# Another order of routing and shared-expert work where attention meets the first feed-forward layer

## The chip, the cores and the metric

The kernel runs on one core of one Trainium2 chip. The metric is the device time of one execution, in microseconds. The core has five engines with their own instruction queues: TensorE (PE, matmuls; its weight loads are PEld), VectorE (DVE), ScalarE (ACT), GpSimd (POOL) and SyncE (SP). An engine works through its queue strictly in the order in which it is written; engines wait for one another by semaphores.

## The reference, cut to what matters

Four batches of 512 tokens with 128 channels pass four layers, each with a residual: attention with 16 heads, a mixture-of-experts layer, a retention layer, and the same mixture-of-experts layer again. The change lies where the attention ends and the first mixture-of-experts layer begins:

```
x = x + attn_a(layernorm(x))
xn = layernorm(x)
scores = xn @ router                       # 8 experts
top 2 of the scores; gates = sigmoid(score) at these two, 0 elsewhere
for each expert e: mid = (xn*gate) @ w_in[e];  sw = (xn*gate) @ w_swiglu[e]
                   out += (silu(mid) * sw) @ w_out[e]
shared = (silu(xn @ w_in_shared) * (xn @ w_swiglu_shared)) @ w_out_shared
x = x + out + shared
```

Only the two chosen experts contribute for a token, so the kernel gathers each expert's tokens into tiles of 128 rows and computes only those.

## The kernel before

Everything is fp32 unless a row says bf16. Batches are counted 0 to 3 (the fourth is batch 3); a batch is four tiles of 128 tokens.

**Attention.** 16 steps, s = 0 to 15: four heads of one batch each; s = 4b + g. A step handles its heads in two pairs p = 0, 1. PE makes scores (L814), ACT their exponentials (L910), POOL masks them (L950) and adds two blocks of sums for each head (`add_two`, L957). DVE finishes those sums (`sums(s, g)`, L995 and L998), inverts the denominators and scales the output (`norm(s, p)`: L981, L983, L985, L990). PE multiplies by values (`average`, L826), sums the denominators (`denominators`, L838, one bank, so it waits until the `norm` before it has read that bank at L981) and projects (`project`, L848) once `norm` is done. After the last `project` of a batch DVE adds it to x (`add`, L1004).

**Routing a batch** is a chain over engines: statistics (`route_stats_dve`, L249 to L254), a power on POOL (L258), normalised rows (`route_normalise_dve`, L241), transposition on PE (`route_turn_pe`, L381), copy on ACT (`route_turned_act`, L420), router scores on PE (`route_score_pe`, L392), copy on ACT (`route_scored_act`, L425), both picks on DVE (`route_pick_dve`, L303 to L326; part 0 the first pick, part 1 the second with the counts), running counts on PE (`route_count_pe`, L404 to L415), copy on ACT (`route_counted_act`, L451), slots on DVE (`route_slots_dve`, L338 to L347); beside it gates and gated rows on ACT (`route_gates_act`, L434 and L436; `route_rows_act`, L444). Then POOL writes the rows to DRAM with eight indirect DMAs for each batch, each of 128 rows (`scatter_pool`, L464). Routing of batches 0 to 2 lies inside the attention of the next batch; batch 3's lies in the meeting.

**The meeting** (`meet_pe`, `meet_act`, `meet_dve`, with f = 0 for the first mixture layer). The order on each engine is written out by hand. Between the routing of batch 3 stands the shared expert: for each batch b and half c `shared_mid` (L1081, L1082: four 128x512 matmul pieces), `shared_silu` (L1090), `shared_hide` (L1099), then `shared_down` (L1109, 16 pieces) and `shared_add` (L1116). Mids alternate between two pairs of banks and wait for the `hide` two before. POOL in this stretch does the power for batch 3 and the last 16 indirect DMAs, batch 2's eight and then batch 3's.

**Units.** `route_map_dve` (L352 to L374) says which expert each of 40 tiles belongs to. Then SP waits until all scatters have landed, loads tiles one after another, and PE transposes (L1293), multiplies (L1301, eight pieces, and L1309). DVE copies half of each expert's weights first (L1401) and the transposed tile (L1384). The loop over units, the retention layer and the second mixture layer follow.

Of the kernel before, what the change touches and what calls it, by code (L numbers as in the profile page):

```python
# [6 lines left out]
def hybrid_block_kernel(nc: bass.Bass, x_in: bass.AP, w_qk: bass.AP, w_qk_rows: bass.AP, fold: bass.AP,  # L7
# [12 lines left out]
    B, T, D = x_in.shape  # L20
# [35 lines left out]
    with ctx:  # L56
# [361 lines left out]
        def route_turned_act(act, f, b, wide):  # L418
            act.wait_ge(S["x_turned"], f * B + b + 1)
            nc.scalar.activation(turned_of[f][b], wide[:, 0:T], ACT.Copy).then_inc(S["x_copied"], 1)  # L420
# [432 lines left out]
        TURN_A, TURN_B, SMALL = bank[6], bank[3], bank[4]  # L853

        def attn_pe(pe):
            te = nc.tensor
            pe.wait_ge(S["loads_late"], 7 * 16)
            turn(te, 0)
            keep_clock(1)
            for c in range(3):  # L860
                scores(pe, te, 0, 0, c)
            for s in range(STEPS):
                b, g = s // NG, s % NG
                if s < STEPS - 1:
                    pe.wait_ge(S["operands"], s + 1)
                    if b > 0 and g == 3:
                        pe.wait_ge(S["sc_out"], b)
                    elif b > 1 and g == 0:
                        pe.wait_ge(S["cnt_out"], b - 1)
                    turn(te, s + 1)  # L870
                if s == 0:
                    keep_clock(2)
                scores(pe, te, s, 1, 0)
                average(pe, te, s, 0, (0,))
                scores(pe, te, s, 1, 1)
                average(pe, te, s, 0, (1,))
                scores(pe, te, s, 1, 2)
                average(pe, te, s, 0, (2, 3))
                denominators(pe, te, s, 0)
                if s > 0:  # L880
                    project(pe, te, s - 1, 1)
                if s < STEPS - 1:
                    scores(pe, te, s + 1, 0, 0)
                average(pe, te, s, 1, (0,))
                if s < STEPS - 1:
                    scores(pe, te, s + 1, 0, 1)
                if b > 0 and g == 2:
                    route_turn_pe(pe, 0, b - 1, TURN_A)
                average(pe, te, s, 1, (1,))
                if s < STEPS - 1:  # L890
                    scores(pe, te, s + 1, 0, 2)
                average(pe, te, s, 1, (2, 3))
                if b > 0 and g == 2:
                    route_score_pe(pe, 0, b - 1, TURN_A)
                denominators(pe, te, s, 1)
                if b > 0 and g == 3:
                    route_count_pe(pe, 0, b - 1, TURN_A)
                project(pe, te, s, 0)
            project(pe, te, STEPS - 1, 1)

        def attn_act(act):
            se = nc.scalar
# [72 lines left out]
        def attn_dve(dve):  # L975
            dve.sem_inc(S["normed"], 2)
            turned_den, den_inv = oflat[:, 0:T], oflat[:, T:2 * T]

            def norm(s, p, first=False):
                dve.wait_ge(S["denned"], 2 * s + p + 1)  # L980
                ve.transpose(turned_den, DNB[:, :]).then_inc(S["den_used"], 1)  # L981
                ve.drain()
                ve.reciprocal(rec[:, :], turned_den.rearrange("p (j c) -> p j c", c=32)[:, :, 0])  # L983
                ve.drain()
                ve.transpose(den_inv.rearrange("p (j c) -> p j c", c=32),  # L985
                             rec[:, :].rearrange("p (j c) -> p j c", c=1).to_broadcast([P, T // 32, 32]))
                ve.drain()
                if not first:
                    dve.wait_ge(S["outed"], 2 * s + p - 1)
                ve.tensor_tensor(ot[:, p, :], OB[p][:, :], den_inv, ALU.mult).then_inc(S["normed"], 1)  # L990
                ve.drain()

            def sums(s, g):
                dve.wait_ge(S["summed"], HG * s + g + 1)
                ve.tensor_tensor(first_two[:, g, P:3 * P], first_two[:, g, P:3 * P],  # L995
                                 probs[:, g, BLK[2]:BLK[2] + 2 * P], ALU.add)
                ve.drain()
                ve.tensor_tensor(first_two[:, g, 2 * P:3 * P], first_two[:, g, 2 * P:3 * P],  # L998
                                 probs[:, g, BLK[3]:BLK[3] + P], ALU.add).then_inc(S["all_summed"], 1)

            def add(b):
                dve.wait_ge(S["outed"], 2 * NG * (b + 1))
                xs_ = x[:, bass.ds(b * TT, TT), :]
                ve.tensor_tensor(xs_, xs_, PJB[:, :].rearrange("p (t d) -> p t d", t=TT), ALU.add)\  # L1004
                    .then_inc(S["added"], 1)
                ve.drain()

            def operands(s, first=False):
                dve.wait_ge(S["turned"], s + 1)
                if not first:  # L1010
                    dve.wait_ge(S["scored"], 12 * s)
                ve.tensor_copy(qkt[:, :, :].rearrange("p k t -> p (k t)"), TB).then_inc(S["operands"], 1)

            def step(s):
                b, g = s // NG, s % NG
                sums(s, 0)
                sums(s, 1)
                if s > 0:
                    norm(s - 1, 1, s == 1)
                if s < STEPS - 1:  # L1020
                    operands(s + 1)
                sums(s, 2)
                sums(s, 3)
                if b > 0 and g == 0:
                    add(b - 1)
                elif b > 0 and g == 3:
                    route_pick_dve(0, b - 1, 1)
                norm(s, 0, s == 0)
                if b > 0 and g == 0:
                    route_stats_dve(0, b - 1)  # L1030
                elif b > 0 and g == 1:
                    route_normalise_dve(0, b - 1)
                elif b > 0 and g == 2:
                    route_pick_dve(0, b - 1, 0)
                elif b > 0 and g == 3:
                    route_slots_dve(0, b - 1)

            operands(0, True)
            for s in range(STEPS):
                step(s)  # L1040
            norm(STEPS - 1, 1)
            add(B - 1)
# [76 lines left out]
        def meet_pe(pe, f):  # L1119

            if f == 0:
                pe.wait_ge(S["cnt_out"], B - 1)
                for c in range(2):
                    shared_mid_pe(pe, 0, 0, c)
                route_turn_pe(pe, 0, 3, TURN_B)
                shared_mid_pe(pe, 0, 1, 0)
                route_score_pe(pe, 0, 3, SMALL)
                shared_down_pe(pe, 0, 0)
                shared_mid_pe(pe, 0, 1, 1)
                shared_mid_pe(pe, 0, 2, 0)  # L1130
                shared_down_pe(pe, 0, 1)
                route_count_pe(pe, 0, 3, SMALL)
                shared_mid_pe(pe, 0, 2, 1)
                shared_mid_pe(pe, 0, 3, 0)
                shared_down_pe(pe, 0, 2)
                shared_mid_pe(pe, 0, 3, 1)
                shared_down_pe(pe, 0, 3)
                return
# [15 lines left out]
        def meet_act(act, f):  # L1154

            if f == 0:
                shared_silu_act(act, 0, 0, 0)
                route_rows_act(act, 0, 2, (0, 1))
                shared_silu_act(act, 0, 0, 1)
                route_rows_act(act, 0, 2, (2, 3))  # L1160
                route_turned_act(act, 0, 3, TURN_B)
                shared_silu_act(act, 0, 1, 0)
                route_scored_act(act, 0, 3, SMALL)
                shared_silu_act(act, 0, 1, 1)
                shared_silu_act(act, 0, 2, 0)
            else:
                shared_silu_act(act, 1, 1, 0)
                route_turned_act(act, 1, 3, TURN_B)
# [5 lines left out]
            route_counted_act(act, f, 3, SMALL)  # L1174
            route_gates_act(act, f, 3)
            route_rows_act(act, f, 3, range(TT))
            if f == 1:
                shared_silu_act(act, 1, 2, 0)
            shared_silu_act(act, f, 2, 1)
            shared_silu_act(act, f, 3, 0)  # L1180
            shared_silu_act(act, f, 3, 1)
# [1 line left out]
        def meet_dve(f):  # L1183

            if f == 0:
                route_stats_dve(0, 3)
                route_normalise_dve(0, 3)
                shared_hide_dve(0, 0, 0)
                shared_hide_dve(0, 0, 1)
                shared_hide_dve(0, 1, 0)  # L1190
                shared_add_dve(0, 0)
                route_pick_dve(0, 3)
                shared_hide_dve(0, 1, 1)
                shared_add_dve(0, 1)
                shared_hide_dve(0, 2, 0)
                route_slots_dve(0, 3)
                shared_hide_dve(0, 2, 1)
            else:
                route_pick_dve(1, 2, 0)
# [8 lines left out]
                route_slots_dve(1, 3)  # L1208
                shared_hide_dve(1, 2, 0)
                shared_hide_dve(1, 2, 1)  # L1210
            route_map_dve(f, SMALL)
            shared_hide_dve(f, 3, 0)
            shared_add_dve(f, 2)
            shared_hide_dve(f, 3, 1)
# [782 lines left out]
```

## Time and profile before

| what | us |
|---|---|
| three timed runs | 670.49, 668.06, 668.91 |
| their median | 668.91 |
| the profiled execution | 671.47 |
| its span in the trace | 669.7 |

The profiled execution is one run of its own, 2.56 us above the median. Its span is the time from the first to the last instruction in the trace; 1.8 us lie around it. Times inside the trace count from the start of the span.

### The profile page before, as it was taken

How to read it: one execution, taken by the hardware profiler on the slowest of the kernel's cores; microseconds unless marked ns; L12 is line 12 of the kernel's file. 1: busy time of each engine (PE TensorE's matmuls, PEld its weight loads, DVE VectorE, ACT ScalarE, POOL GpSimd, SP SyncE). 2: the span in 40 equal slices, each digit the busy share in tenths (PEclk: the TensorE clock that was granted, in tenths of full speed). 3: DMA queues.
4: the chain of work that ended last, by engine and by line, in shares of the span. 5: the costliest groups of instructions: out<-in, count | busy, mean ns of one | idle time of the engine just before them, and what ended most of it. 6: DMA issues, size and time to landing. Idle time of an engine off the chain costs nothing.

```text
span 669.7 us, 13979 instructions
## 1 busy us (share of the span) xinstructions
PE 560.1 (84%) x3882; PEld 356.5 (53%) x3883; DVE 425.0 (63%) x1244; ACT 295.9 (44%) x777; POOL 366.4 (55%) x568
## 2 busy tenths in 40 slices
PE   4678689999999999988769999888687988599980
PEld 3333234444544544445468887345455766398880
DVE  5778856888887888875535552665367666354543
ACT  2688424444455445523325553324333424155550
POOL 5777557767558868854415556032223566345560
PEclk9989799999999999998979999998889678899995
DMA  8999400000000000000112222300000011122216
GB/s 288 383 378 377 176 1 2 1 0 2 1 1 5 13 14 9 13 17 25 33 49 81 76 79 77 89 1 2 1 1 1 25 33 40 51 77 79 74 61 196
DMA packets 40357, 47.43 MB, mean 71 GB/s; under 512 B 4464, under 2 KB 27632, under 8 KB 40048
## 3 DMA queue, kind: packets, MB, share of 16 engines
q1 hardware_dynamic: 35696, 37.30, 17.1%
q0 software_dynamic: 4608, 9.48, 4.1%
q8 instruction: 26, 0.43, 0.3%
q14 instruction: 27, 0.22, 0.1%
HBM read 16.16 MB, written 30.60 MB: 70 GB/s over the span
## 4 chain that ended last, share of the span: by engine, by line
PE 46%; DVE 22%; issue 9%; POOL 8%; ACT 5%; DVEq 4%; DMA 3%; POOLq 2%; SPq 1%; ACTq 0%
PE bank L1301 13%; PE bank L1309 5%; PE bank L826 3%; POOL slot_rows L464 3%; PE bank L1667 3%; PE bank L848 3%; DVE first_two L995 3%; PE bank L1293 2%; POOL first_two L957 2%; PE bank L814 2%; DVE o L985 2%; DVE ot L990 2%; PE bank L1109 2%; ACT probs L910 2%; PE bank L474 2%
## 5 line engine op out<-in xcount | busy, mean ns | idle before, releaser
L910 ACT ACTIVATE probs<-bank 128x512 f32<-128x512 f32 (+1 forms) x192 | 88.6, 524 | 98.4 <-PE bank L814 98.4
L1222 POOL DMA_INDIRECT results<-big,homes x80 | 76.6, 957 | 77.4 <-ACT big L1364 76.8
L1301 PE MATMUL bank<-big,probs 128*128 128x128 f32 x640 | 94.9, 294 | 1.5
L950 POOL TENSOR_SCALAR_AFFINE_SELECT probs<-probs 128x128 f32<-128x128 f32 (+1 forms) x192 | 64.5, 352 | 48.6 <-ACT probs L910 45.6
L826 PE MATMUL bank<-probs,big 128*64 128x256 f32 (+3 forms) x512 | 89.7, 451 | 0.0
L1301 PEld LDWEIGHTS bank<-big,probs 128*128 128x128 f32 x640 | 81.8, 200 | 10.7 <-issue 5.4
L957 POOL TENSOR_TENSOR first_two<-probs 128x384 f32<-128x384 f32 x64 | 62.4, 997 | 6.3 <-issue 6.3
L1356 ACT ACTIVATE big<-bank 128x256 f32<-128x256 f32 x80 | 30.7, 383 | 69.4 <-PE bank L1301 68.9
L1383 DVE COPY homes<-big 128x1 int32 (+1 forms) x80 | 12.3, 154 | 69.8 <-PE bank L1293 69.8
L995 DVE TENSOR_TENSOR first_two<-first_two,probs 128x256 f32<-128x256 f32 x64 | 42.3, 661 | 16.0 <-POOL first_two L957 15.6
L1598 POOL TENSOR_SCALAR_AFFINE_SELECT big<-big 128x512 f32<-128x512 f32 x32 | 20.0, 648 | 57.4 <-ACT big L1786 57.3
L1309 PE MATMUL bank<-wfo,big 128*128 x320 | 48.8, 276 | 0.4 <-DVE big L1389 0.4
L848 PEld LDWEIGHTS bank<-wo,ot 128*128 128x128 f32 x256 | 31.8, 195 | 27.2 <-DVE ot L990 24.9
L848 PE MATMUL bank<-wo,ot 128*128 128x128 f32 x256 | 37.9, 292 | 9.2 <-DVE ot L990 8.1
L1309 PEld LDWEIGHTS bank<-wfo,big 128*128 128x128 f32 x320 | 42.2, 193 | 0.7 <-issue 0.7
L826 PEld LDWEIGHTS bank<-probs,big 128*64 128x64 f32 x512 | 28.4, 135 | 22.8 <-issue 14.4
L464 POOL DMA_INDIRECT slot_rows<-big,slots x32 | 31.5, 985 | 14.6 <-ACT big L444 7.5
L464 POOL DMA_INDIRECT slot_rows<-qks,slots x32 | 31.0, 967 | 14.0 <-issue 8.6
L474 PE MATMUL bank<-wv,cst 128*128 128x512 f32 x84 | 38.6, 597 | 0.0
L814 PEld LDWEIGHTS bank<-qkt 32*128 32x128 bf16 x256 | 9.6, 91 | 51.0 <-ACT probs L910 45.6
L814 PE MATMUL bank<-qkt 32*128 32x512 bf16 (+3 forms) x256 | 33.9, 302 | 1.4 <-ACT probs L910 1.4
L1389 DVE TENSOR_TENSOR big<-big,bank 128x256 f32<-128x256 f32 x80 | 32.8, 410 | 3.1 <-ACT big L1356 3.1
(240 smaller groups left out, 1119.7 us busy)
## 6 DMA issues: line engine op xcount, KB each, us to landing
slot_rows<-blank SPq DMA_DIRECT2D x2, 9804.0 KB, 52.2
big<-slot_rows SPq DMA_DIRECT2D x80, 64.5 KB
qks<-results SPq DMA_DIRECT2D x16, 256.0 KB, 4.8
wff<-in_ffn_in SPq DMA_DIRECT2D x1, 2304.0 KB, 12.1
results<-big,homes POOLq DMA_INDIRECT x80
wfo<-in_ffn_out SPq DMA_DIRECT2D x1, 1152.0 KB, 13.8
x<-in_x_in SPq DMA_DIRECT2D x4, 256.0 KB, 3.2
out<-x SPq DMA_DIRECT2D x4, 256.0 KB, 2.7
```

What stands on the lines that cost most here:

```text
L464: nc.gpsimd.indirect_dma_start(xg[f][:, :], bass.IndirectOffsetOnAxis(slots[:, c:c + 1], 0), rows_of[f][t // TT][:, k, t % TT, :], None)\
L474: nc.tensor.matmul(bank[7][:, :], ident, wv[:, 0:512], start=True, stop=True)
L814: last = te.matmul(SB[(2 * c + i) % 3][:, off:off + T - k * P], qkt[row, 1, k * P:(k + 1) * P], qkt[row, 0, k * P:T], start=True, stop=True)
L826: te.matmul(OB[p][DV * i:DV * (i + 1), k * P:T], Vs[:, s, k, 2 * p + i, :], probs[:, 2 * p + i, BLK[k]:BLK[k] + T - k * P], start=(k == 0) ...
L848: last = te.matmul(PJB[:, t * P:(t + 1) * P], ot[:, p, t * P:(t + 1) * P], wo[:, 2 * g + p, :], start=(g == 0 and p == 0 and t == 0), stop ...
L910: se.activation(probs[:, 2 * p + i, 512 * c:512 * c + WIDTH[c]], SB[(2 * c + i) % 3][:, 0:WIDTH[c]], ACT.Exp).then_inc(S["expd"], 1)
L950: last = ge.affine_select(out=blk, in_=blk, compare_op=ALU.is_ge, fill=0.0, base=0, pattern=[[0, n], [1, P]] if n > 1 else [[1, P]], chann ...
L957: ge.tensor_tensor(first_two[:, g, :], probs[:, g, P:T], probs[:, g, BLK[1]:BLK[1] + T - P], ALU.add)\
L995: ve.tensor_tensor(first_two[:, g, P:3 * P], first_two[:, g, P:3 * P], probs[:, g, BLK[2]:BLK[2] + 2 * P], ALU.add)
L1222: nc.gpsimd.indirect_dma_start(yg[f][:, :], bass.IndirectOffsetOnAxis(homes[:, j:j + 1], 0), ys[:, j % NB, :], None).then_inc(stored_y[j % ...
L1301: last = te.matmul(MID[k][:, c * P:(c + 1) * P], wst[:, k, c * P:(c + 1) * P], xT[:, k, :], start=True, stop=True)
L1309: last = te.matmul(OUTB[k % 2][:, 0:D], hid[:, k, c * P:(c + 1) * P], wfo[:, w, c, :], start=(c == 0), stop=(c == 1))
```

## The change

In attention, DVE's second pick of a batch (`route_pick_dve(..., 1)`, in the steps with g = 3 of batches 1 to 3, so s = 7, 11, 15) moves from behind the second pair's sums to ahead of them. For batch 2 the counts (PE) and slots (DVE), until now inside step 15, move out: the counts behind the very last projection, the slots behind the statistics of batch 3. In the first meeting all three engines get another order for batch 3: one shared mid before the wait for the counts, the scores directly behind the transposition, the pick ahead of the first shared down, the counts ahead of both of the first downs, the map ahead of the sixth `hide`, ACT's silu for batch 2's first half behind the gated rows. The second meeting (f = 1) keeps its order. No operation is added, dropped or given another size.

```diff
 attn_pe, step s:
-                if b > 0 and g == 3:
+                if 0 < b < B - 1 and g == 3:
                     route_count_pe(pe, 0, b - 1, TURN_A)
                 project(pe, te, s, 0)
             project(pe, te, STEPS - 1, 1)
+            route_count_pe(pe, 0, B - 2, TURN_A)
 attn_dve, step s:
+                if b > 0 and g == 3:
+                    route_pick_dve(0, b - 1, 1)
                 sums(s, 2)
                 sums(s, 3)
                 if b > 0 and g == 0:
                     add(b - 1)
-                elif b > 0 and g == 3:
-                    route_pick_dve(0, b - 1, 1)
                 norm(s, 0, s == 0)
...
-                elif b > 0 and g == 3:
+                elif 0 < b < B - 1 and g == 3:
                     route_slots_dve(0, b - 1)
 meet_pe:
             if f == 0:
+                shared_mid_pe(pe, 0, 0, 0)
                 pe.wait_ge(S["cnt_out"], B - 1)
-                for c in range(2):
-                    shared_mid_pe(pe, 0, 0, c)
+                shared_mid_pe(pe, 0, 0, 1)
                 route_turn_pe(pe, 0, 3, TURN_B)
+                route_score_pe(pe, 0, 3, SMALL)
                 shared_mid_pe(pe, 0, 1, 0)
-                route_score_pe(pe, 0, 3, SMALL)
+                shared_mid_pe(pe, 0, 1, 1)
+                route_count_pe(pe, 0, 3, SMALL)
                 shared_down_pe(pe, 0, 0)
-                shared_mid_pe(pe, 0, 1, 1)
                 shared_mid_pe(pe, 0, 2, 0)
                 shared_down_pe(pe, 0, 1)
-                route_count_pe(pe, 0, 3, SMALL)
                 shared_mid_pe(pe, 0, 2, 1)
 meet_act:
                 shared_silu_act(act, 0, 0, 0)
                 route_rows_act(act, 0, 2, (0, 1))
                 shared_silu_act(act, 0, 0, 1)
+                route_turned_act(act, 0, 3, TURN_B)
                 route_rows_act(act, 0, 2, (2, 3))
-                route_turned_act(act, 0, 3, TURN_B)
+                route_scored_act(act, 0, 3, SMALL)
                 shared_silu_act(act, 0, 1, 0)
-                route_scored_act(act, 0, 3, SMALL)
                 shared_silu_act(act, 0, 1, 1)
-                shared_silu_act(act, 0, 2, 0)
...
             route_rows_act(act, f, 3, range(TT))
-            if f == 1:
-                shared_silu_act(act, 1, 2, 0)
+            shared_silu_act(act, f, 2, 0)
 meet_dve:
                 route_stats_dve(0, 3)
+                route_slots_dve(0, 2)
                 route_normalise_dve(0, 3)
                 shared_hide_dve(0, 0, 0)
                 shared_hide_dve(0, 0, 1)
+                route_pick_dve(0, 3)
                 shared_hide_dve(0, 1, 0)
+                route_slots_dve(0, 3)
+                shared_hide_dve(0, 1, 1)
                 shared_add_dve(0, 0)
-                route_pick_dve(0, 3)
-                shared_hide_dve(0, 1, 1)
+                route_map_dve(0, SMALL)
+                shared_hide_dve(0, 2, 0)
                 shared_add_dve(0, 1)
-                shared_hide_dve(0, 2, 0)
-                route_slots_dve(0, 3)
                 shared_hide_dve(0, 2, 1)
             else:
...
-            route_map_dve(f, SMALL)
+                route_map_dve(1, SMALL)
```

## Rows read from the trace of the kernel before

**Rows 1.** The profile's page: the span, and the last chain's shares by engine.
```profile
span 669.7 us, 13979 instructions
...
PE 46%; DVE 22%; issue 9%; POOL 8%; ACT 5%; DVEq 4%; DMA 3%; POOLq 2%; SPq 1%; ACTq 0%
```

**Rows 2.** The chain that ended last, where units begin: start, duration, what.
```profile
335.41 2.30 DMA slot_rows<-big,slots
...
342.14 1.77 PE bank L1301 x8
```

**Rows 3.** Groups by line, 304 to 337: operation, count, busy us, mean ns, idle before.
```profile
L464 POOL DMA_INDIRECT slot_rows<-big,slots x16 | 15.4, 963 | 11.7 <-ACT big L444 7.5 <-issue 4.3
```

**Rows 4.** Timeline of POOL in the meeting: start, duration, operation, idle before and releaser.
```profile
310.08 1.03 POOL L464 DMA_INDIRECT slot_rows<-big,slots  x1 [0.83 <-ACT big L444]
...
326.57 0.96 POOL L464 DMA_INDIRECT slot_rows<-big,slots  x1 [6.62 <-ACT big L444]
```

**Rows 5.** Timeline of DVE in steps 14 and 15.
```profile
285.79 0.83 DVE L307 TENSOR_TENSOR tmpe<-tmpe,cst 128x32 f32<-128x32 f32 x1
...
292.21 1.20 DVE L995 TENSOR_TENSOR first_two<-first_two,probs 128x256 f32<-128x256 f32 x1 [0.70 <-POOL first_two L957]
...
294.39 0.18 DVE L303 TENSOR_REDUCE top<-sc 128x4 f32<-128x32 f32 x1
...
296.51 0.72 DVE L981 STREAM_TRANSPOSE o<-bank 128x512 f32<-128x512 f32 x1
...
298.43 0.69 DVE L990 TENSOR_TENSOR ot<-bank,o 128x512 f32<-128x512 f32 x1
299.93 0.19 DVE L338 TENSOR_TENSOR cnt<-cnt,eoff 128x32 f32<-128x32 f32 x1 [0.81 <-ACT cnt L451]
```

**Rows 6.** Timeline of POOL in steps 14 and 15: its additions.
```profile
284.60 1.98 POOL L957 TENSOR_TENSOR first_two<-probs 128x384 f32<-128x384 f32 x2 [0.24 <-issue]
...
291.18 1.95 POOL L957 TENSOR_TENSOR first_two<-probs 128x384 f32<-128x384 f32 x2 [0.24 <-issue]
```

**Rows 7.** Timeline of PE from step 15 on.
```profile
297.37 0.44 PE L838 MATMUL bank<-probs,ones 128*64 128x128 f32 x4 [2.35 <-DVE o L981]
...
299.52 1.14 PE L848 MATMUL bank<-wo,ot 128*128 128x128 f32 x8
303.66 2.07 PE L848 MATMUL bank<-wo,ot 128*128 128x128 f32 x8 [3.00 <-DVE ot L990]
...
317.33 1.02 PE L1081 MATMUL bank<-big,wff 128*128 128x512 f32 x2
...
320.91 2.05 PE L1109 MATMUL bank<-wfo,big 128*128 128x128 f32 x16 [1.70 <-DVE big L1099]
```

**Rows 8.** Timeline of ACT in the meeting.
```profile
300.52 1.28 ACT L1090 ACT_TABLE_LOAD   x1
308.08 0.60 ACT L1090 ACTIVATE big<-bank 128x512 f32<-128x512 f32 x1 [6.28 <-PE bank L1082]
308.57 1.26 ACT L444 ACTIVATE big<-big,gts 128x128 f32<-128x128 f32 x4
```

**Rows 9.** Timeline of DVE in the meeting and at the start of the units.
```profile
309.28 1.11 DVE L241 TENSOR_SCALAR big<-x,mv,lninv 128x128 f32<-128x128 f32 x4 [1.09 <-POOL lninv L258]
...
316.41 0.18 DVE L303 TENSOR_REDUCE top<-sc 128x4 f32<-128x32 f32 x1
...
324.46 0.19 DVE L338 TENSOR_TENSOR cnt<-cnt,eoff 128x32 f32<-128x32 f32 x1 [0.18 <-ACT cnt L451]
...
328.62 0.16 DVE L352 TENSOR_SCALAR ints<-bank 128x8 int32<-128x8 f32 x1
...
332.01 0.68 DVE L1099 TENSOR_TENSOR big<-big,bank 128x512 f32<-128x512 f32 x1
...
338.34 0.49 DVE L1401 COPY probs<-wff 128x256 f32 x2 [1.62 <-issue]
```

**Rows 10.** Windows: stretch, length, busy PE, PEld, DVE, ACT, POOL, PE clock, DMA.
```profile
340.00:342.00 2.00, 0.66 (x3) 0.47 (x3) 0.55 (x3) 0.00 (x0) 0.00 (x0) 0.73 0.23 59
```

## The prediction

> **What bounds the kernel now.** I read the page first: PE carries the largest share of the chain that ended last, but only 46%, and POOL and DVE have parts of it [rows 1]; the share over the whole span says little of a change in one place. So I read that chain where the change lies. From step 15 on it runs over DVE (pick, norm), PE (the two last projects), DVE and POOL (statistics, power), then through batch 3's routing, and ends in POOL's indirect DMAs: the last is issued at 335.41, and the units' first real matmuls run at 342.14, 6.73 later [rows 2]. These 6.73 are DMA landing, SP's register work, a load and a transposition; the change touches none of them. POOL issues sixteen such DMAs in the stretch, 0.963 each with 0.30 between them, so one each 1.264, yet it sits idle 11.7 in all [rows 3]. The large hole is visible in its timeline: before batch 3's first DMA at 326.57 it waited 6.62 for the gated rows of ACT [rows 4]. The question is therefore by how much the first of the sixteen moves forward and how much of that hole closes. Last I read the four compute engines side by side from 284 to 345 and placed the new order in them, each engine in its written order.
>
> **The pick moved ahead of the sums (steps 7, 11, 15).** The eight operations of the second pick took 2.12 (294.39 to 296.51) [rows 5]. In step 15 DVE stood idle 0.70 before the sums, until POOL's first addition was ready, so the pick can start at 291.51. At first sight that fills a hole: sums 2 and 3 would go unhindered behind it, and norm(15,0) start at 295.1 instead of 296.51, a gain of 1.4. But POOL adds from 291.18 to 293.13 in two operations of about 0.98 [rows 6], and DVE operations beside POOL's additions are stalled: the L995 at 292.21 took 1.20 and ended 0.28 after the additions did; an operation of the pick itself, L307, took 0.83 in step 14 and ended with the additions of 284.60 to 286.58, against 0.27 on average in the undisturbed pick [rows 5, 6]. So I let two of the pick's operations be stopped, one by each addition; five are left at 293.2, 1.3 in all, then both sums, which need about 1.45 undisturbed (2.18 from 292.21 to 294.39, less the stall). Norm(15,0) starts at 296.1: 0.4 gained, with ends 0 and 1.4. The page "SBUF — State Buffer" of the Trainium skill, section "SBUF: two separate sides", speaks against this move: a port pair shared with GpSimd is locked for a whole instruction against a DVE instruction with two SBUF inputs. By that rule the gain would be the 0.4, without it 1.4; the trace agrees with the rule in the two stretched rows. In steps 7 and 11 DVE comes later to this place (a copy of operands is in front of it), so less of the addition is left to fill: 0.2 each, ends 0 and 0.4.
>
> **Counts and slots of batch 2 moved out of step 15.** Norm(15,0) took 2.61 (296.51 to the end of L990 at 299.12 [rows 5]). Then DVE waited for the counts and made the slots, and norm(15,1), of the same length, ended just before the last project at 303.66 [rows 7], so began at 301.0: 1.88 between the two norms. Now they follow each other: 296.1, 298.7, 301.35. The last project starts at 301.4, 2.25 earlier. It took 2.07 for what took 1.14 at 299.52; the idle time ahead of it was 3.00, and the clock had fallen, while 2.35 ahead of the denominators left those matmuls at their usual length [rows 7]. In the new order PE waits 1.5 there, so I count the short form: it ends at 302.55 against 305.73, 3.2 earlier (2.2 if the clock falls after all).
>
> From there to the normalising DVE needed 3.55 (305.73 to 309.28, L1004, statistics, POOL's power [rows 9]): 306.1. PE counts from 302.6 to 303.7 (counts and denominators together took 2.15, half each [rows 7]), ACT's copy is out at 303.95, and DVE's slots (about 1.1, from 299.93 to the 301.0 above) run from 305.0 beside POOL's power, which DVE waited 1.09 for [rows 9]. They cost 0.2 to 0.3 of excess over that cover; without it they would cost 1.1. Batch 3 is normalised at 307.5, 2.9 earlier than 310.39.
>
> **ACT behind the last exponentials.** Before, the counts, gates and the table load (1.28 at 300.52 [rows 8]) lay in the wait for the last norm. Now all are behind the counts: 303.95, 304.5, table until 305.8, silu (0.5 until the next operation) 306.3, then rows at 0.31 each [rows 8]. The first tile (two of them) is out at 306.9. Before it was out at 309.2, and the DMA's record began at 310.08 [rows 4], 0.88 later; so now at 307.8. This is only 2.3 earlier, although attention ends 3.2 earlier: the difference is the cover that ACT's small chain lost.
>
> **Batch 3's routing.** Transposition until 308.2 on PE, ACT's copy directly behind silu until 308.8, scores on PE until 309.7 with no mid between them, ACT's last two tiles of batch 2 until 310.1, copy of the scores 310.3. The pick starts at 310.35 against 316.41 [rows 9]; it no longer waits for the first shared down and add. It takes 3.75 (316.41 to the hide that released PE at 320.91, less its 0.75 [rows 7, 9]), ends at 314.1, and has its `either` out 0.6 before that. PE fills the wait with mids (1,0) and (1,1), about 1.75 each (L1081's 1.02 for two of its four pieces, partly overlapped [rows 7]), until 313.2. Counts 313.5 to 314.8; before they stood behind a down of 2.05 that began at 320.91. Slots start at 315.1 against 324.46 [rows 9], 9.4 earlier, done at 316.2; first gated tile 316.3.
>
> **POOL.** Batch 2's eight DMAs from 307.8 take until 317.9 (8 x 1.264). Batch 3's rows would allow 317.2. So the hole of 6.62 is gone and POOL runs sixteen in a row: the last starts at 307.8 + 15 x 1.264 + 0.1 = 326.85, 8.55 earlier. Unit matmuls could then run at 333.6.
>
> **The rest of the meeting** must be done by then. After the counts PE has four mids and four downs: 4 x 1.75 + 4 x 2.05 = 15.2 from 314.8, and 1.3 of waiting ahead of the last down, as it has today ahead of others: 331.3. Map on DVE (3.4, 328.62 to 332.01 [rows 9]) runs from 317.7 to 321.2, beside PE's mid and down. DVE's last add ends at about 331.7; then 1.62 of register work, weight copies 0.49 [rows 9], the tile's copy 0.3: 334.1. DVE is 0.5 later than the DMA. Units start at 334.1 instead of 342.14: 8.0. The other mids, silus, hides and adds that changed places cost nothing by themselves: the POOL queue of 20 us covers them; if that cover went, each down would be 2.05. Before, PE stood idle ahead of the units, and the granted clock fell (0.73 on average over 340 to 342, so it was at 1.2 GHz for about half of it [rows 10]); eight matmuls took 1.77 [rows 2]. Now the idle time is some 1.3 and 1 instead of 4.6. Staying at 2.4 GHz would give up to 0.9 for each of the first two units, so 0 to 1.7; I take 0.6, since 3.00 of idle was enough for a fall.
>
> **Sum.** 8.0 (units) + 0.4 (steps 7 and 11) + 0.6 (clock) = 9.0. The profiled execution of 671.47 would become 662.5. It was 2.56 above the median of the timed runs, so the forecast for a median is 668.91 - 9.0 = 659.9. Behind the units nothing is changed and the units keep PE busy, so nothing gives the time back.
>
> **Rivals.**
> 1. POOL's first DMA hardly moves: slots of batch 2 (306.2 by my schedule, 0.8 ahead of need) or ACT's table load come later, at 310. Sixteen in a row from 310.08 end with a start at 329.1: 6.4 + 0.4 = 6.8, so 662.1; with the low clock for the last project or a late DVE 5 to 7.4. For it: three small chains now end within 1 us there. Against: each duration is measured.
> 2. DVE's pick is not stopped by the additions (1 more), the clock holds (1.1 more): 10.4 to 12, so about 657.5. Against: the two stretched rows.
> 3. The meeting turns from POOL-bound to PE-bound and slower: PE now waits for batch 3's pick with both downs and five mids behind it. Every us that the pick is late beyond 314.1 is a us at the end. It decides at counts ending at 322.9, 8 later; with counts at 327 the run would be 4 slower, 673. For it is only that PE's order is strict; the scores would have to come as late as 318 to 322, which is later than today.
> 4. The change does not do what it says: the routing chain is not what the units wait for, something else (load of tiles, SP) is: 668.9. Against: the chain goes through the DMAs without a gap, and POOL's hole is 6.62.
>
> **How the numbers follow.** Forecast as worked out, 7.4 to 10.4 gained: 0.74. Rival 1: 0.13; rival 2: 0.08; rival 3: 0.02; rival 4 (within 0.5%, 3.3 us, about what a measurement of this kernel can tell from no change): 0.03. The likeliest is 659.9. The range takes the forecast and most of both neighbours: gains of 4.9 to 11.9, 657.0 to 664.0. Faster 0.95, same 0.03, slower 0.02.
>
> **What would show it.** DVE: L303 right behind L990 in step 15 with one or two stretched operations; norm(15,1) directly behind norm(15,0). PE: the last L848 x8 short, L404 behind it. POOL: sixteen L464 in one run at 1.264, without the 6.6 of idle. Last scatter about 326.5, unit matmuls about 333.7. Wrong it would be if the first scatter stayed at 310, if POOL still showed a hole between the batches, or if the units waited for DVE's copies by more than 1 us.

## The result and the profile after

| | before | after |
|---|---|---|
| median of 19 timed runs | 672.01 | 666.86 |
| lowest to highest | 667.84 to 678.15 | 661.18 to 669.43 |
| profiled execution | 671.47 | 661.18 |
| its span | 669.7 | 659.4 |

The ratio of after to before is 0.9907, with a 95% interval of 0.9885 to 0.993: of 672.01 that is 6.2 us, and the two medians lie 5.15 apart. The forecast was 9.0 faster, at 659.9, in a range of 657.0 to 664.0. The direction was right; the forecast gain was 1.45 times the measured 6.2, and the time, 666.86, lies outside the range. Of the 7.0 between 659.9 and 666.86, 3.1 are the base: three runs of the kernel before had a median of 668.91, nineteen have 672.01.

The two profiled executions differ by 10.3, more than the timed medians do. Before anything is read from that pair it has to be split, because 2.9 of it lies ahead of the first edit. So I count all times from the first value matmul of attention (L826), at 99.47 in the trace of before and 96.53 in that of after. "Gained" is what after is ahead of before at the same place; the predicted column has the 0.4 for steps 7 and 11 taken in.

| place, us from the first value matmul | before | after | gained | predicted |
|---|---|---|---|---|
| step 14's second projection begins | 192.09 | 192.05 | 0.0 | 0.4 |
| last projection ends | 206.26 | 203.09 | 3.2 | 3.6 |
| meeting's first scatter begins | 210.61 | 210.30 | 0.3 | 2.7 |
| its last scatter begins | 235.94 | 229.53 | 6.4 | 9.0 |
| first unit matmul | 242.47 | 238.28 | 4.2 | 8.4 |
| first units end | 311.44 | 305.89 | 5.5 | 9.0 |
| second units' first matmul | 483.39 | 477.23 | 6.2 | 9.0 |
| span ends | 570.23 | 562.87 | 7.4 | 9.0 |

Up to the last projection the forecast held but for 0.4. It lost 2.0 more between there and the first scatter, and 1.6 more between the last scatter and the units. The page and the chain of after (lines from L827 on have moved by one):

```profile
span 659.4 us, 13979 instructions
...
PE 47%; DVE 24%; issue 8%; POOL 6%; DVEq 5%; ACT 4%; DMA 3%; POOLq 2%; SPq 1%; ACTq 0%
```

POOL's share fell from 8% to 6% and DVE's rose [rows 1]. The chain that ended last no longer passes through POOL's scatters at the start of the units (start, duration, what):

```profile
330.52 0.69 DVE x L1117
331.21 0.05 DVEq L1217
...
331.34 0.03 DVEq L1379
...
331.38 0.04 SPq L1268
...
332.61 1.89 DMA big<-slot_rows
...
335.02 1.77 PE bank L1302 x8
```

And what SP waited for between 322 and 345 (who, on whom, total, times, longest):

```profile
SPq L1261 <- DMA slot_rows<-big,slots: 287.8, 1, 287.8
SPq L1268 <- DVEq L1379: 2.0, 1, 2.0
```

SP had its scatters, and then waited 2.0 us for DVE. L1379 and L1380 are the two `sem_inc`s with which DVE opens its unit work, and the trace books both at L1379; SP's loads wait for the second, four `u_copied` credits ("the tile buffers are free"). It stands behind DVE's last add (L1117, ended at 331.21), and SP waits for it before its first tile load. In the kernel before the chain went from the last scatter straight to the load [rows 2].

DVE in step 15 and behind it:

```profile
287.84 0.69 DVE L991 TENSOR_TENSOR ot<-bank,o 128x512 f32<-128x512 f32 x1
288.62 0.19 DVE L303 TENSOR_REDUCE top<-sc 128x4 f32<-128x32 f32 x1
288.88 0.35 DVE L305 TENSOR_TENSOR tmpe<-sc,top 128x32 f32<-128x32 f32 x1
289.31 0.88 DVE L307 TENSOR_TENSOR tmpe<-tmpe,cst 128x32 f32<-128x32 f32 x1
...
293.09 0.70 DVE L982 STREAM_TRANSPOSE o<-bank 128x512 f32<-128x512 f32 x1
...
295.79 0.72 DVE L982 STREAM_TRANSPOSE o<-bank 128x512 f32<-128x512 f32 x1
```

The pick follows the norm directly and two of its operations are stretched, 0.35 and 0.88 instead of 0.19. The second norm starts 2.70 behind the first, where it was 4.49. PE and its clock:

```profile
295.75 1.16 PE L848 MATMUL bank<-wo,ot 128*128 128x128 f32 x8 [0.72 <-DVE ot L991]
298.46 1.16 PE L848 MATMUL bank<-wo,ot 128*128 128x128 f32 x8 [1.55 <-DVE ot L991]
...
301.03 2.06 PE L1082 MATMUL bank<-big,wff 128*128 128x512 f32 x2
302.88 1.91 PE L1083 MATMUL bank<-big,wff 128*128 128x512 f32 x2
304.59 1.91 PE L1082 MATMUL bank<-big,wff 128*128 128x512 f32 x2
...
328.43 2.05 PE L1110 MATMUL bank<-wfo,big 128*128 128x128 f32 x16 [1.41 <-DVE big L1100]
333.38 0.33 PE L1294 MATMUL bank<-cst,big 128*128 128x128 f32 x1 [2.90 <-DMA big<-slot_rows]
```

```profile
298.00:300.00 2.00, 1.54 (x14) 1.54 (x14) 0.75 (x2) 0.00 (x0) 0.00 (x0) 0.97 0.00 0
300.00:302.00 2.00, 2.00 (x7) 1.51 (x8) 1.76 (x11) 0.61 (x3) 0.00 (x0) 0.50 0.00 0
302.00:304.00 2.00, 2.00 (x4) 0.94 (x3) 1.78 (x12) 1.28 (x1) 1.04 (x1) 0.50 0.00 0
```

The last projection has its short form of 1.16, as forecast [rows 7]. But the clock column, the last but two, is 0.50 from 300 on, the level of 1.2 GHz. It fell behind the last projection, during the counts, and PE's busy column is full there: the idle time that preceded was spread over three gaps (1.89 before the denominators, 0.72, 1.55). The first mids took 1.91 for two pieces where 1.02 is usual [rows 7]. ACT and POOL:

```profile
302.04 1.28 ACT L1091 ACT_TABLE_LOAD   x1
304.83 0.60 ACT L1091 ACTIVATE big<-bank 128x512 f32<-128x512 f32 x1 [1.51 <-PE bank L1083]
305.33 1.27 ACT L444 ACTIVATE big<-big,gts 128x128 f32<-128x128 f32 x4
```

```profile
306.83 1.03 POOL L464 DMA_INDIRECT slot_rows<-big,slots  x1 [3.70 <-ACT big L444]
...
317.06 0.95 POOL L464 DMA_INDIRECT slot_rows<-big,slots  x1 [0.37 <-ACT big L444]
...
326.06 0.96 POOL L464 DMA_INDIRECT slot_rows<-big,slots  x1 [0.30 <-issue]
```

ACT waited 1.51 for the slow mid before its silu, with its table load long done (303.32), and the gated rows stand behind that silu. POOL's sixteen DMAs then run without a hole, 19.23 from the first to the last: the 6.62 ahead of batch 3's [rows 4] has become 0.37.

### The profile page after: what moved, and what is told of

It reads as the page before. It is cut to its first block, busy times and chain, and to the rows that moved or that the text cites. A ratio compares the mean times of both kernels' runs of the same rounds, so it can differ in the third digit from the quotient of the medians.

```text
span 659.4 us, 13979 instructions
## 1 busy us (share of the span) xinstructions
PE 558.6 (85%) x3882; PEld 356.7 (54%) x3883; DVE 426.3 (65%) x1244; ACT 296.7 (45%) x777; POOL 367.4 (56%) x568
## 4 chain that ended last, share of the span: by engine, by line
PE 47%; DVE 24%; issue 8%; POOL 6%; DVEq 5%; ACT 4%; DMA 3%; POOLq 2%; SPq 1%; ACTq 0%
PE bank L1302 13%; PE bank L1310 5%; PE bank L826 3%; PE bank L1668 3%; DVE first_two L996 2%; PE bank L848 2%; PE bank L1110 2%; DVE o L986 2%; DVE ot L991 2%; PE bank L1294 2%; DVE first_two L999 2%; POOL slot_rows L464 2%; PE bank L814 2%; PE bank L392 2%; PE bank L474 2%
## 5 line engine op out<-in xcount | busy, mean ns | idle before, releaser
L1302 PE MATMUL bank<-big,probs 128*128 128x128 f32 x640 | 92.8, 289 | 1.4
L826 PE MATMUL bank<-probs,big 128*64 128x256 f32 (+3 forms) x512 | 89.7, 451 | 0.0
L1302 PEld LDWEIGHTS bank<-big,probs 128*128 128x128 f32 x640 | 80.0, 196 | 10.7 <-issue 5.7
L996 DVE TENSOR_TENSOR first_two<-first_two,probs 128x256 f32<-128x256 f32 x64 | 40.4, 632 | 15.4 <-POOL first_two L958 14.9
L826 PEld LDWEIGHTS bank<-probs,big 128*64 128x64 f32 x512 | 28.4, 135 | 22.8 <-issue 14.4
```

Of the source, the lines that this page charges most:

```text
L826: te.matmul(OB[p][DV * i:DV * (i + 1), k * P:T], Vs[:, s, k, 2 * p + i, :], probs[:, 2 * p + i, BLK[k]:BLK[k] + T - k * P], start=(k == 0) ...
L1302: last = te.matmul(MID[k][:, c * P:(c + 1) * P], wst[:, k, c * P:(c + 1) * P], xT[:, k, :], start=True, stop=True)
```

## The experiments

Times in the expectations and below count from the first value matmul, unless said otherwise. Ratios are to the kernel before on the same chip.

**Parts of the change alone.** First the pick.

```diff
 kernel before, attn_dve step:
+                if b > 0 and g == 3:
+                    route_pick_dve(0, b - 1, 1)
                 sums(s, 2)
...
-                elif b > 0 and g == 3:
-                    route_pick_dve(0, b - 1, 1)
```

> The kernel before, with only the second pick moved ahead of the second pair's sums in steps 7, 11 and 15. Theory (POOL's additions stop the pick's operations as they stopped the sums): 0 in steps 7 and 11, 0.4 in step 15, the last projection ends 0.3 to 0.5 earlier than 206.3 from the first value matmul; total within 0.5 us of before. Rival (the idle time ahead of the sums is filled): 1.4 in step 15 alone, total 1.5 us shorter.

Measured: the last projection ended at 205.89, 0.37 earlier. In steps 7 and 11 nothing: step 14's second projection began at 192.19 against 192.09. The DVE rows show both stretched operations:

```profile
292.58 0.36 DVE L305 TENSOR_TENSOR tmpe<-sc,top 128x32 f32<-128x32 f32 x1
293.01 0.88 DVE L307 TENSOR_TENSOR tmpe<-tmpe,cst 128x32 f32<-128x32 f32 x1
```

POOL added in this trace from 291.90 to 293.85, and the second operation ended at 293.89. So the theory holds and the 1.4 falls. The timed ratio was 0.9938 (0.9902 to 0.9974), which is more than 0.4 us and outside the 0.5 that the theory allowed. The trace puts that elsewhere: at the last scatter this kernel was ahead by 0.4, at the end of the first units by 1.7, at the second units by 3.4, with the same instructions; the last section has more on such differences.

Then batch 2's counts and slots.

```diff
 kernel before:
-                if b > 0 and g == 3:
+                if 0 < b < B - 1 and g == 3:
                     route_count_pe(pe, 0, b - 1, TURN_A)
...
             project(pe, te, STEPS - 1, 1)
+            route_count_pe(pe, 0, B - 2, TURN_A)
...
                 route_stats_dve(0, 3)
+                route_slots_dve(0, 2)
                 route_normalise_dve(0, 3)
```

> The kernel before, with only one part of the change: batch 2's counts behind the last projection and its slots behind batch 3's statistics. Times count from the first value matmul. Theory: the two norms follow each other (1.9 us less) and the last projection keeps the upper clock (1 us less), so it ends 2.8 earlier than 206.3, at 203.5; but ACT's chain from the counts (copy, gates, table load) loses its cover, so the first scatter of the meeting comes 0 to 1 earlier than 210.6, the last scatter likewise (before 235.9), the units 0 to 1.5 earlier; total within 1.5 us of before. Rival (the whole gain passes on): first scatter, last scatter and units all 2.8 earlier.

Measured: last projection 203.81 (2.5 earlier), first scatter 209.13 (1.5), last scatter 233.70 (2.2), units 240.15 (2.3); ratio 0.9976 (0.9947 to 1.0006). The first scatter lies 5.3 behind the projection where it was 4.35, so ACT's chain costs about 1 of the gain, and first scatter, last scatter and units all moved by more than the theory allowed (1, 1 and 1.5). The clock was low for 3.4 us here too, from 197.8 on. Most of the gain passes on in the trace; timing does not tell it from nothing.

Then the order in the meeting, with attention as before (edit: the changed kernel with both diffs above undone).

> The kernel before, with only the meeting's new order on the three engines (counts and slots of batch 2 stay in step 15, the picks stay behind the sums). Theory (the order in the meeting closes POOL's hole): last projection as before at 206.3 from the first value matmul, first scatter at 210.6, sixteen scatters in a row or nearly, the last at 229.8 to 231 instead of 235.9; units at 239.5 to 241 instead of 242.5, released by DVE's credit behind the last add. Rival (the counts' move gives most of it): last scatter later than 233.

Measured: the last projection at 208.08, because the clock fell once inside attention at 196.7 of the span and cost 1.6 there. First scatter 213.53, last 232.58, 19.05 for sixteen, no hole. The first scatter misses the expected 210.6 even less the 1.6; the clock was low for 10 us from 201.5 on. Less the 1.6, the last scatter is at 231.0, at the edge of what the theory had, 4.9 earlier than before; the rival wanted it later than 233, and even as measured it is not. Units 240.75, less 1.6 then 3.3 earlier. Ratio 0.9898 (0.9851 to 0.9946), which timing does not tell from that of the whole change. At the last scatter the three parts add up to 0.4 + 2.2 + 4.9 = 7.5; the whole gave 6.2 to 7.0 in three traces. By the traces the meeting's order is the largest part; the three timed ratios together give more than the whole does, so they are no measure of the parts.

**What holds the start of the units.** One line of the changed kernel moves.

```diff
 meet_dve(f), f == 0:
+                ve.sem_inc(S["u_copied"], NB)
                 route_stats_dve(0, 3)
...
 units_dve:
                 dve.sem_inc(S["hidden"], NB)
-                dve.sem_inc(S["u_copied"], NB)
```

> The changed kernel, with one edit: the four credits that allow SP the first tile loads (u_copied) are given at the start of DVE's meeting instead of behind its last add. Times are counted from the first value matmul (L826) of the trace; the changed kernel has its last scatter at 229.5 and its first unit matmul at 238.3. Theory (the units now wait for DVE's credit, which stands behind the meeting's last add): SP loads as soon as the scatters have landed, the first unit matmul comes 1.0 to 1.3 earlier, at about 237.1, then held by DVE's copies; the total 1.2 us shorter. Rival (POOL's last scatter sets the start of the units): nothing moves, 238.3.

Measured: first unit matmul at 236.32, 1.96 earlier than in the changed kernel, 6.96 behind the last scatter, where the changed kernel has 8.75. Two differences of the clock nearly cancel in this pair: a fall in attention cost this trace 1.9, and the fall behind the last projection, below, was spared. SP's wait for L1379 is gone from the list:

```profile
SPq L1262 <- DMA slot_rows<-big,slots: 288.1, 1, 288.1
SPq L1269 <- DVE big L1385: 2.4, 5, 0.6
```

Ratio 0.9834 (0.9771 to 0.9897). As expected DVE's copies hold the units next, by 0.35:

```profile
334.38 2.04 PE L1303 MATMUL bank<-big,probs 128*128 128x128 f32 x8 [0.35 <-DVE probs L1402]
```

How much of the 1.96 is the moved line, the pair with filled gaps below shows. The same trace answers the other question without having been made for it. Here the clock did not fall behind the last projection, for the same instructions and the same three gaps:

```profile
304.00:306.00 2.00, 2.00 (x8) 1.04 (x8) 1.68 (x12) 1.50 (x4) 0.24 (x1) 1.00 0.00 0
```

```profile
308.40 1.03 POOL L464 DMA_INDIRECT slot_rows<-big,slots  x1 [1.60 <-ACT big L444]
```

The projection ended at 303.24, so the first scatter comes 5.16 behind it; in the changed kernel's first trace it was 7.21, and the forecast had 5.25. The low clock there costs 2.05. DVE's last add ends 28.61 behind the projection here, 31.59 in the changed kernel's first trace, and 29.15 in the forecast: at that place the low clock costs 3.0.

**Filling PE's gaps.**

```diff
 changed kernel, attn_pe, last step (bank 0 is free then):
+                if s == STEPS - 1:
+                    hold_clock(512, 512)
                 denominators(pe, te, s, 1)
+                if s == STEPS - 1:
+                    hold_clock(256)
...
+            hold_clock(512, 128)
             project(pe, te, STEPS - 1, 1)
```

> The changed kernel, with matmuls added whose results nobody reads (1024, 256 and 640 columns) in PE's three idle gaps around the last two projections. Theory (the clock falls in these gaps and makes the first two shared mids 1.7 us each slower): granted clock 1.00 from there on, the first two mids 1.7 instead of 3.4 each, the first scatter of the meeting 1.0 to 1.5 earlier than 210.3 from the first value matmul, the last add 2 to 3 earlier, the first unit matmul at 235.5 to 236.5; total 2 to 3 us shorter. Rival (ACT's table load and gates hold the first gated rows): the first scatter moves by less than 0.4, the units by less than 1.

Measured: the clock stayed up at the first two mids, and the first scatter came 5.16 behind the projection. But then it fell in the next sparse stretch, in the mids of batch 1:

```profile
311.10 1.93 PE L1092 MATMUL bank<-big,wff 128*128 128x512 f32 x2
312.82 1.92 PE L1093 MATMUL bank<-big,wff 128*128 128x512 f32 x2
```

These stand, with one more mid behind them, ahead of batch 3's counts. The counts came late, and POOL had a hole of 0.94 before batch 3. Units at 238.57, later than the expected 235.5 to 236.5. But this trace too had a fall in attention, which cost 1.6: less that, the units come at 237.0, 1.3 earlier than in the changed kernel. Timing shows none of it: ratio 0.9922 (0.9887 to 0.9957), no better than the change. The clock held in the filled gaps, here and in the next run, and fell behind them; as it held once without any filling, this does not prove that the filling did it. Both edits together:

> The changed kernel with both edits: early credits, and matmuls in the three gaps. Theory: gains add, first unit matmul at 234.3 to 235.5 from the first value matmul (238.3 in the changed kernel), total 3 to 4 us shorter than the changed kernel. Rival (one bound hides behind the other, POOL's sixteen scatters then set the start): no further gain over the better of the two alone.

Measured: first scatter 208.39, last 228.24 with the same kind of hole (0.97), units 235.92, ratio 0.984 (0.9794 to 0.9886). The units miss the expected 234.3 to 235.5, and the ratio is what the credits give alone. Here PE waited 0.99 for DVE's weight copies.

These two runs differ in the moved line alone, and in both the clock fell at nearly the same place in the meeting, 212.0 and 210.8. DVE's last add and the first unit matmul, without the moved line and with it:

```profile
333.54 0.69 DVE L1127 TENSOR_TENSOR x<-x,bank 128x512 f32<-128x512 f32 x1 [2.14 <-PE bank L1120]
337.82 1.38 PE L1312 MATMUL bank<-big,probs 128*128 128x128 f32 x8
```

```profile
332.02 0.69 DVE L1127 TENSOR_TENSOR x<-x,bank 128x512 f32<-128x512 f32 x1 [2.14 <-PE bank L1120]
335.24 1.13 PE L1313 MATMUL bank<-big,probs 128*128 128x128 f32 x8 [0.99 <-DVE probs L1412]
```

The add ends 5.14 and 5.15 behind the last scatter, the units begin 8.73 and 7.68 behind it: the moved line is worth 1.05, as the theory for it alone had it (1.0 to 1.3). In all eight traces of this meeting without early copies DVE's last add sets the start: the units begin 3.50 to 3.63 behind its end with the late credits (five traces), 2.53 with the early ones (three).

**The changed kernel again.**

> The changed kernel once more, unedited. Theory (the 2.9 us by which its first trace was ahead at the first value matmul is where the low clock fell in the projection stage, and belongs to no edit; so is the low clock behind the last projection): the first value matmul comes anywhere from 96.5 to 100, the last projection again at 203.1 from there plus about 2 us for each fall of the clock inside attention, and the first scatter 5.2 behind the projection's end where the clock stays up, 7.2 where it falls. Rival (the edits cause both): first value matmul at 96.5 again, first scatter again 7.2 behind the projection.

Measured: first value matmul at 100.80, last projection 203.33, first scatter 209.88 (6.55 behind it; the clock was low for 3.4 us from 304.7 on, where it was low for 6.8 in the first trace), last 228.96, units 236.75. Ratio 0.9895 (0.9837 to 0.9952). So the 2.9 at the start belonged to no edit. Over 13 traces of ten kernels, all with the same projection stage, that place lay between 96.53 and 101.18.

**Toward a better version.** With the early credits, two further edits: DVE's register reads and first two weight copies ahead of the last hides, and ACT's first gated tile ahead of the first silu.

```diff
 meet_dve, f == 0:
                 shared_hide_dve(0, 2, 1)
+                begin_units_dve(0)       # the three expert numbers
...
             shared_add_dve(f, 2)
+            first_copies_dve(0)          # two weight halves
             shared_hide_dve(f, 3, 1)
 meet_act, f == 0:
+                route_rows_act(act, 0, 2, (0,))
                 shared_silu_act(act, 0, 0, 0)
-                route_rows_act(act, 0, 2, (0, 1))
+                route_rows_act(act, 0, 2, (1,))
```

> The changed kernel with early credits, and further: DVE reads the expert numbers and copies the first two weight halves ahead of the last two hides, and ACT writes the first gated tile of batch 2 ahead of the first silu. Theory: the first scatter comes 0.6 to 1 earlier than the 210.3 of the run with early credits alone, the last at 228.5, the first unit matmul at 235.0 to 235.6 (236.3 there), since DVE's copies no longer hold it; total 1 us less than with credits alone. Rival (batch 3's rows open a hole in POOL's queue again): last scatter stays at 229.4 and only the 0.4 of the copies is gained.

Measured: first scatter at 207.12, 1.3 earlier than the best so far, but the last at 229.74: 22.6 for sixteen instead of 19. Batch 3's rows open the hole again, the rival's case, though the clock was also low for 6.8 us behind the projection here, and what share of the hole that has was not separated. The units began 6.64 behind the last scatter, against 6.96. Ratio 0.9841 (0.9802 to 0.988). Without the rows' new order, and beside the two others on one chip:

> The changed kernel with early credits and with DVE's reading of the expert numbers and first two weight halves moved ahead of the last two hides (without the other order of ACT's rows). Theory: the first unit matmul 6.5 to 6.7 behind the last scatter, as in the kernel before, against 6.9 to 7.7 with credits alone; sixteen scatters in a row; total 0.3 to 0.9 us less than with credits alone, which timing may not tell apart.

> The same kernel as the earlier run with early credits alone (the changed kernel, u_copied credits at the start of DVE's meeting), with more rounds and beside the changed kernel on one chip. Theory: 1.5 to 2 us less than the changed kernel in the units' start (first unit matmul 6.9 behind the last scatter instead of 7.8 to 8.8), total 0.2% to 0.5% less. Rival (its 0.9834 against 0.9907 was where the clock fell): no difference from the changed kernel.

> The changed kernel once more, as the base for the two others on this chip: last projection 203.1 to 203.4 from the first value matmul where the clock does not fall in attention, last scatter at 229 to 229.6, first unit matmul 7.8 to 8.8 behind it. From the end of the first units to the second units' first matmul 170 to 172 where the clock stays low for at most 3.4 us some 52 us behind the end of the first units, 175 where it is low for 6.8 us there. Ratio to before 0.988 to 0.993.

| kernel | median | ratio to before | last scatter | first unit matmul | behind it |
|---|---|---|---|---|---|
| changed | 665.92 | 0.9899 (0.9862 to 0.9936) | 229.71 | 238.36 | 8.65 |
| with credits | 661.59 | 0.9854 (0.9805 to 0.9902) | 230.35 | 237.30 | 6.95 |
| credits, copies early | 662.51 | 0.9858 (0.9814 to 0.9902) | 228.79 | 235.36 | 6.57 |

The one with credits had a fall of the clock in attention, 1.5 of its last scatter. Behind the last scatter it is 1.7 ahead of the changed kernel. By the pair above 1.0 of that is the moved line; the other 0.7 is DVE's last add, 4.42 behind the last scatter instead of 5.15, and the clock was low there for 3.4 us instead of 6.8. In the second trace of the changed kernel, also with 3.4, the add is at 4.29 and the units at 7.79, only 0.84 more than with credits. The medians differ by 4.3 us, but the intervals overlap: timing shows the version with credits ahead of the kernel before, and does not settle by how much it beats the changed one. The early copies gain another 0.4 in the trace and nothing that timing shows.

## Why the prediction was wrong in its size

1. **The pick ahead of the sums.** Step 15: 0.4 predicted, 0.37 alone and 0.45 in the changed kernel (5.70 from norm to norm before, 5.25 after). The row's reading was right: two operations are stopped, one by each of POOL's additions. The page "SBUF — State Buffer" of the Trainium skill, section "SBUF: two separate sides", has a lock by which a DVE instruction with two SBUF inputs and one of GpSimd shut each other out for a whole instruction. The trace agrees, with 0.35 and 0.88 for operations of 0.19. Steps 7 and 11: 0.2 each predicted, 0.0 measured; what I gave them was a guess.
2. **Counts and slots out of step 15.** Right: the last projection ended 3.17 earlier, 3.2 was the sum without steps 7 and 11.
3. **"In the new order PE waits 1.5 there, so I count the short form."** True of the projection itself. The step that failed is what I did not ask: whether the clock holds behind it. In the three traces of the changed kernel it fell 0.3 to 0.6 behind the projection, and in three of the four with credits and unfilled gaps too; in the first run with credits it did not. At the first scatter that costs 2.05 where it is low for 6.8 us and 1.4 where for 3.4; at DVE's last add it costs 3.0 and 1.3. Why it falls in one run and not in another was not found.
4. **ACT's chain.** Right where the clock held: 5.16 behind the projection, 5.25 predicted.
5. **Batch 3's routing and POOL.** Right: sixteen scatters in one run, 19.0 to 19.2.
6. **"SP's register work, a load and a transposition; the change touches none of them."** This is the second step that failed. I saw that DVE would be late, and priced only its own copies, 2.4 behind its last add (334.1 less 331.7). I missed that DVE's credits let SP load at all. In the trace before, that edge was hidden because DVE had finished at 336.72, ahead of the landing at 337.7. In the changed kernel the last scatter came 6.4 earlier and DVE's last add only 2.6, so the credit was the last to arrive: the units began 3.60 behind the add instead of 2.4. With the line moved it was 2.53, as priced.
7. **The clock at the units.** 0.6 predicted; the units took 1.36 less in the first trace (68.97 to 67.61) and 0.6 less in the second.

In the first trace the units begin 4.2 short of the forecast gain. That is 2.4 up to DVE's last add (31.59 behind the projection, 29.15 forecast: the low clock cost 3.0 there, and the forecast was 0.5 too long), 1.2 of credits, 0.4 for steps 7 and 11, and 0.2 because the forecast counted from 342.14 of the chain, where the timeline of before has the first unit matmul at 341.94. The units gave 0.8 more back than I had counted, so 3.5 were missing at their end. In the second trace, with 3.4 us of low clock, 2.7 were missing at the start of the units.

At the end of the first units the gain was 5.5, 6.3 and 5.5 in three traces of the changed kernel, against 9.0; the timed 6.2 agrees with these. The miss of the absolute time has the base of three runs in it as well: 3.1 us.

Rival 1, which had 0.13, described the outcome better than the forecast: the first scatter hardly moves, sixteen in a row follow, the last is 6.4 earlier, a gain of 6.8, or 5 to 7.4 with a low clock or a late DVE. Its reasons were not the ones: neither batch 2's slots nor the table load held the first scatter, but the mid at the low clock. And one sign of being wrong that the prediction names, a first scatter that stays at 310, is there in substance: 306.83 in the trace, but only 0.3 earlier when counted from the first value matmul.

## What to carry to other kernels

When a stage is made to end earlier by removing its longest wait, list every semaphore that the next stage's first instructions wait on, and where each is given, also those that arrived long ago in the old trace. A credit that means only "this buffer is free" should be given as soon as it is true, not where its owner happens to begin the next stage. And one pair of traces is not a difference: find the first edited place and subtract what lies ahead of it, and price one moved line from two traces in which the clock fell at the same places.

## What the runs showed that I had not expected

TensorE's clock moves these times by several microseconds, about as much as the change does. In four of the thirteen traces the granted clock fell once beside the first projection of step 7, in kernels with the pick early and late, and everything behind came 1.5 to 1.9 later. That projection in the last run with credits, 1.93 where 1.16 is usual:

```profile
194.37 1.93 PE L848 MATMUL bank<-wo,ot 128*128 128x128 f32 x8
```

The retention layer has two lengths. From the end of the first units to the second units' first matmul, nine traces have 169.3 to 172.0 and four have 174.9 to 175.1, over all kernels. The long four all have 6.8 us of low clock some 52 us behind the end of the units; the others have 3.4 or none there. The second trace of the changed kernel and its first, over ten us at that place:

```profile
456.00:466.00 10.00, 8.03 (x52) 3.84 (x52) 4.14 (x10) 3.02 (x5) 1.23 (x2) 0.66 0.01 2
```

```profile
452.00:462.00 10.00, 6.22 (x66) 3.21 (x62) 5.61 (x16) 3.02 (x5) 1.63 (x3) 1.00 0.01 2
```

The changed kernel's nineteen runs reach from 661 to 669, and its three profiled executions took 661.18, 665.09 and 668.61. Between the lowest and the highest of these, 4.3 lie ahead of the first value matmul and 3.6 in the retention layer; between the two lower ones, 3.05 of 3.9 lie ahead of the first value matmul. So both places bear on the spread; the other runs left no trace. What decides between the two lengths was not tried, and whether a kernel can be made to fall on one side stays open.
